# Attention with queries and keys turned by crossbar DMA transposes, the loop over batches written out, and the maxima copied by ScalarE

### What is the reference?

```python
def _L0_xattn_ref(x, ctx, pos_map, ctx_pos_map, Wq, Wkv, Wout, bout):
    ...
    q = (x @ Wq).reshape(b, n, N_HEADS, HEAD_DIM)
    k, v = jnp.split(ctx @ Wkv, 2, axis=-1)
    ...
    q = apply_axial_rope(q, pos_map)
    k = apply_axial_rope(k, ctx_pos_map)
    scale = 1.0 / np.sqrt(HEAD_DIM).astype(np.float32)
    logits = jnp.einsum('bqhd,bkhd->bhqk', q, k) * scale
    w = jax.nn.softmax(logits, axis=-1)
    attn = jnp.einsum('bhqk,bkhd->bqhd', w, v)
    attn = attn.reshape(b, n, N_HEADS * HEAD_DIM)
    return attn @ Wout + bout
...
x = x + _L0_xattn_ref(_layernorm(x, axis=-1), ctx_1024, fside_BxSx2_0, fside_BxSx2_0, ...)
x = x + _L0_ffn_ref(_layernorm(x, axis=-1), ...)
```

### What does the change do?

The transposes of keys and queries on TensorE and ScalarE's copies of their results are gone. In their place SyncE issues, in each period, one DMA transpose of the keys (step 1) and one of the queries (step 3) of batch `b+2`, and the four `kz` copies follow at step 5, each ahead of or behind the transfers of maxima that stand in the same order. `kz` and `qst` have three buffers instead of two and `kT` two instead of one; the scratch tiles `t1`, `t2`, `rot` and `raw_wsg` share memory. ScalarE copies the maxima at the odd steps, ahead of its exponential of that step. All loops over periods are written out.

```diff
-            for n in range(-3, 2):
-                period(Batch(n // 2, n % 2))
-            with eng.Fori(0, 5) as i:
-                for u in range(2):
-                    period(Batch(i, 2 + u))
-            for n in range(12, NB + 1):
-                period(Batch(n // 2, n % 2))
+            for n in range(-3, NB + 1):
+                period(Batch(n))
...
         def split(eng, m):
...
             for w in (1, 0):
                 eng.wait_ge(consts2, 6)
+                if m.n >= 2 and w:
+                    eng.wait_ge(kT_in[m.par], 16 * m.half)
+                if m.n >= 2 and not w:
+                    eng.wait_ge(qst_in[(m.n - 2) % 3], 16 * ((m.n - 2) // 3 + 1))
...
+            def turn_keys(m):
+
+                sp.wait_ge(tokst_ok, 2 * m.n + 1)
+                if m.n >= 2:
+                    sp.wait_ge(kz_in[(m.n - 2) % 3], 64 * ((m.n - 2) // 3 + 1))
+                sp.dma_start_transpose(kT[m.par][:, :, :], tokst[m.par][:, 1, :, :].rearrange("p h s -> p (h s)")).then_inc(kT_in[m.par], 16)
+
+            def turn_queries(m):
+
+                sp.wait_ge(tokst_ok, 2 * m.n + 2)
+                if m.n >= 3:
+                    sp.wait_ge(st_mm, QUADS * (m.n - 2))
+                sp.dma_start_transpose(qst[m.third][:, :, :], tokst[m.par][:, 0, :, :].rearrange("p h s -> p (h s)")).then_inc(qst_in[m.third], 16)
+
+            def place_keys(m):
+
+                if m.n < 3:
+                    sp.wait_ge(kz_zero, m.n + 1)
+                else:
+                    sp.wait_ge(st_mm, QUADS * (m.n - 2))
+                sp.wait_ge(kT_in[m.par], 16 * (m.half + 1))
+                for j in range(4):
+                    sp.dma_start(kz[m.third][32 * j:32 * j + 32, j, :, :],
+                                 kT[m.par][32 * j:32 * j + 32, :, :]).then_inc(kz_in[m.third], 16)
+
             def period(b):
-                m1, m4 = b + 1, b + 4
-                if inside(m1):
-
-
-                    if isinstance(b.n, int) and b.n < 1:
-                        sp.wait_ge(kz_zero, 2)
-                        sp.wait_ge(kT_ok, m1.n + 1)
-                    else:
-                        sp.wait_ge(exp_ok, QUADS * b.n)
-                    for j in range(4):
-                        sp.dma_start(kz[m1.par][32 * j:32 * j + 32, j, :, :],
-                                     kT[32 * j:32 * j + 32, :, :]).then_inc(kz_in[m1.par], 16)
+                m1, m2, m4 = b + 1, b + 2, b + 4
                 for g in (1, 3, 5, 7):
...
+                    if g == 1 and inside(m2):
+                        turn_keys(m2)
+                    if g == 3 and inside(m2):
+                        turn_queries(m2)
+                    if g == 5 and inside(m2):
+                        place_keys(m2)
...
+            def evac_max(m, half):
+                k = 4 * m.n + half
+                act.wait_ge(mxT_mm, k + 1)
+                at_least(act, mr_in[half % 2], 16 * (2 * m.n + half // 2))
+                act.copy(mxs[half % 2][:, :], SB[1][0:8, 0:P // 2].bitcast(F16)).then_inc(mxs_ok, 1)
...
                 for g in range(QUADS):
+                    if g % 2 == 1:
+                        who, half = (b, (g + 3) // 2) if g < 5 else (m1, (g - 5) // 2)
+                        if inside(who):
+                            evac_max(who, half)
...
-                    if g == 1 and inside(m1):
-                            at_least(act, qstT_mm, m1.n + 1)
-                            at_least(act, st_mm, QUADS * b.n)
-                            act.copy(qst[m1.par][:, :, :], M0[:, :].bitcast(F16).rearrange("p (q t) -> p q t", q=QUADS)).then_inc(qst_ok, 1)
...
-                    if g == 6 and inside(m2):
-                        at_least(act, kstT_mm, m2.n + 1)
-                        if inside(m1):
-                            act.wait_ge(kz_in[m1.par], 64 * (m1.half + 1))
-                        act.copy(kT[:, :, :], M1[:, :].bitcast(F16).rearrange("p (q t) -> p q t", q=QUADS)).then_inc(kT_ok, 1)
...
             def logits_q(m, u):
 
                 if u == 0:
-                    at_least(pe, qst_ok, m.n + 1)
-                    pe.wait_ge(kz_in[m.par], 64 * (m.half + 1))
+                    pe.wait_ge(qst_in[m.third], 16 * (m.turn + 1))
+                    pe.wait_ge(kz_in[m.third], 64 * (m.turn + 1))
...
-                    if g == 1 and inside(m1):
-                        transpose_q(m1)
...
-                    if g == 5 and inside(m2):
-                        transpose_k(m2)
```

More of the change, by code:

```diff
@@ L59, with __init__ @@
 class Batch:
-    def __init__(self, half, par):
-        self.half, self.par = half + par // 2, par % 2
-        self.n = 2 * self.half + self.par
+    def __init__(self, n):
+        self.n, self.half, self.par, self.third, self.turn = n, n // 2, n % 2, n % 3, n // 3
     def __add__(self, k):
-        return Batch(self.half, self.par + k) if k >= 0 or self.par + k >= 0 else Batch(self.half - 1, self.par + k + 2)
+        return Batch(self.n + k)
 def at_least(eng, sem, count):
-    if not isinstance(count, int) or count > 0:
+    if count > 0:
         eng.wait_ge(sem, count)
@@ L103, in __init__ @@
         self.first_in = sem("first_in")
-        self.pair_in = [sem(f"pair_in{n}") for n in range(RESIDENT)]
-        self.sem = sem
+        self.pair_in = {pair: sem(f"pair_in{pair}") for pair in range(RESIDENT, NPAIR)}
         self.w_gu = w_gu.rearrange("e (c p) f -> p e c f", p=P)
@@ L115, in more @@
         self.dn.append(memory[0:IH, gu:gu + dn].rearrange("p (e m n) -> p e m n", e=2, m=2))
-        self.pair_in.append(self.sem(f"pair_in{len(self.pair_in)}"))
     def load_first(self, eng, pair, part):
@@ L127, in load @@
         for e in range(2):
-            eng.dma_start(self.gu[place][:, e], self.w_gu[:, 2 * pair + e]).then_inc(self.pair_in[place], 16)
-        eng.dma_start(self.dn[place], self.w_dn[:, 2 * pair:2 * pair + 2]).then_inc(self.pair_in[place], 16)
+            eng.dma_start(self.gu[place][:, e], self.w_gu[:, 2 * pair + e]).then_inc(self.pair_in[pair], 16)
+        eng.dma_start(self.dn[place], self.w_dn[:, 2 * pair:2 * pair + 2]).then_inc(self.pair_in[pair], 16)
     def wait(self, eng, pair):
@@ L135, in wait @@
         else:
-            eng.wait_ge(self.pair_in[pair % len(self.gu)], 48)
+            eng.wait_ge(self.pair_in[pair], 48)
 class Ahead:
@@ L188, in attention @@
         xcT = [sb(f"xcT{i}", [P, 3, P]) for i in range(2)]
-        t1 = sb("t1", [P, 2 * D])
-        t2 = sb("t2", [P, 2 * D])
-        rot = sb("rot", [P, 2 * D])
+        turned = sb("turned", [P, 3, 2 * D])
+        t1, t2, rot = (turned[:, i, :] for i in range(3))
         tokst = [sb(f"tokst{i}", [P, 2, NH, SLOT], F16) for i in range(2)]
-        qst = [sb(f"qst{i}", [P, QUADS, P], F16) for i in range(2)]
-        kT = sb("kT", [P, QUADS, P], F16)
-        kz = [sb(f"kz{i}", [P, 4, QUADS, P], F16) for i in range(2)]
+        qst = [sb(f"qst{i}", [P, QUADS, P], F16) for i in range(3)]
+        kT = [sb(f"kT{i}", [P, QUADS, P], F16) for i in range(2)]
+        kz = [sb(f"kz{i}", [P, 4, QUADS, P], F16) for i in range(3)]
         V = [sb(f"V{i}", [P, NH * SLOT + SLOT]) for i in range(2)]
@@ L210, in attention @@
         turns = sb("turns", [P, 2, NB, 2, 2])
-        raw_wsg = sb("raw_wsg", [P, DK, 2 * SHARED])
+        raw_wsg = turned[:, :, :].rearrange("p a n -> p (a n)")[:, 0:DK * 2 * SHARED].rearrange("p (c n) -> p c n", c=DK)
         RC = sb("RC", [P, NB, 4, 2])
@@ L229, in attention @@
         rot_ok, hi_ok = ([sem(f"{n}_{w}") for w in "qk"] for n in ("rot_ok", "hi_ok"))
-        qstT_mm, kstT_mm, qst_ok, kT_ok = sem("qstT_mm"), sem("kstT_mm"), sem("qst_ok"), sem("kT_ok")
-        kz_in = [sem(f"kz_in{i}") for i in range(2)]
+        kT_in = [sem(f"kT_in{i}") for i in range(2)]
+        qst_in, kz_in = ([sem(f"{n}_in{i}") for i in range(3)] for n in ("qst", "kz"))
         v_mm, v_ok = sem("v_mm"), sem("v_ok")
@@ L241, in periods @@
         def periods(eng, period):
-            for n in range(-3, 2):
-                period(Batch(n // 2, n % 2))
-            with eng.Fori(0, 5) as i:
-                for u in range(2):
-                    period(Batch(i, 2 + u))
-            for n in range(12, NB + 1):
-                period(Batch(n // 2, n % 2))
+            for n in range(-3, NB + 1):
+                period(Batch(n))
         def inside(b, lo=0, hi=NB - 1):
-            return not isinstance(b.n, int) or lo <= b.n <= hi
+            return lo <= b.n <= hi
         def split(eng, m):
@@ L310, in period @@
                         sp.wait_ge(mxs_ok, k + 1)
-                        sp.dma_start(qst[who.par][MAXROW:P:SLOT, 2 * half:2 * half + 2, :],
+                        sp.dma_start(qst[who.third][MAXROW:P:SLOT, 2 * half:2 * half + 2, :],
                                      mxs[half % 2][:, :]).then_inc(mr_in[half % 2], 16)
@@ L348, in period @@
                     add_bias(b + 3)
-                    if isinstance(b.n, int) and b.n == -3:
-                        for i in range(2):
```

(37 more changed lines are left out.)

### What does the profiler show before the change?

The page is one execution under the profiler, slowest core; times in us unless marked ns, Lnnn a source line. Parts: engine busy times, 40 slices in busy tenths (PEclk is TensorE's granted clock), DMA queues, the critical chain, the costliest instruction groups (busy, mean ns, idle before and its releaser), DMA issues. The chain is left out here.

```text
span 390.8 us, 9518 instructions
## 1 busy us (share of the span) xinstructions
PE 325.1 (83%) x3094; PEld 217.2 (56%) x3094; DVE 241.2 (62%) x667; ACT 202.1 (52%) x390; POOL 146.9 (38%) x239
## 2 busy tenths in 40 slices
PE   0768999999999999999977387978998986999930
PEld 0436676767777776777655233454765753444420
DVE  4395778677677777778665445899741168444410
ACT  3236776767867777876766473643223432233310
POOL 4544443324444333444000400264588300444460
PEclk9986999999999999999999669999999899999985
DMA  7411104435444453533200033011133554933345
GB/s 180 150 34 36 30 20 136 113 107 145 120 120 125 111 141 109 142 106 93 61 22 2 14 133 129 1 29 54 55 92 91 164 166 142 304 60 38 47 47 215
DMA packets 33293, 37.93 MB, mean 97 GB/s; under 512 B 7808, under 2 KB 27568, under 8 KB 33200
## 3 DMA queue, kind: packets, MB, share of 16 engines
q1 hardware_dynamic: 22610, 22.03, 19.2%
q10 hardware_dynamic: 8030, 11.93, 10.5%
q0 software_dynamic: 2624, 3.61, 5.7%
HBM read 26.36 MB, written 8.96 MB: 90 GB/s over the span
## 5 line engine op out<-in xcount | busy, mean ns | idle before, releaser
L386 ACT ACTIVATE pw<-bank 128x512 f32<-128x512 f32 x128 | 76.7, 600 | 45.7 <-PE bank L617 34.8
L493 DVE TENSOR_REDUCE mx<-bank 128x4 f16<-128x512 f32 x128 | 87.2, 684 | 16.4 <-PE bank L593 15.8
L263 POOL TENSOR_TENSOR rot<-t 128x256 f32<-128x256 f32 x30 | 21.2, 726 | 93.1 <-DVE t L486 93.1
L606 PE MATMUL bank<-qst,kz 128*128 128x128 f16 x512 | 50.0, 221 | 4.1 <-DMA qst<-mxs 3.5
L593 PE MATMUL bank<-kz,qst 128*128 128x512 f16 x128 | 49.4, 387 | 1.8 <-issue 1.3
L606 PEld LDWEIGHTS bank<-qst,kz 128*128 128x128 f16 x512 | 37.4, 99 | 17.2 <-DMA qst<-mxs 6.3
L927 POOL DMA_INDIRECT acc<-ac,dst x16 | 23.6, 1472 | 43.4 <-ACT ac L1005 33.4
L617 PE MATMUL bank<-pw,V 128*32 128x128 f32 x1024 | 34.7, 276 | 0.0
L1253 PE MATMUL mbank<-hT,WSG 128*128 128x512 f16 (+1 forms) x144 | 32.0, 379 | 0.0
L617 PEld LDWEIGHTS bank<-pw,V 128*32 128x32 f32 x1024 | 25.9, 109 | 9.0 <-issue 6.8
L500 DVE COPY mxs<-bank 8x128 f16<-8x128 f16 x64 | 13.2, 207 | 23.6 <-PE bank L597 23.5
(11 more groups left out here) (195 smaller groups left out, 620.9 us busy)
## 6 DMA issues: line engine op xcount, KB each, us to landing
ring_gu<-in_L_ffn_w_gate_up ACTq DMA_DIRECT2D x20, 352.0 KB
kz<-kT SPq DMA_DIRECT2D x64, 64.0 KB, 2.0
ring_dn<-in_L_ffn_w_down ACTq DMA_DIRECT2D x10, 352.0 KB
ring_gu<-in_L_ffn_w_gate_up SPq DMA_DIRECT2D x8, 352.0 KB
X<-in_x SPq DMA_DIRECT2D x4, 512.0 KB, 7.3
table<-ac SPq DMA_DIRECT2D x8, 256.0 KB, 2.1
acc<-X SPq DMA_DIRECT2D x4, 512.0 KB, 3.1
out<-acc SPq DMA_DIRECT2D x4, 512.0 KB, 5.6
```

The costliest lines, as they stand in the source:

```text
L263: eng.tensor_tensor(rot[:, part], t1[:, part], t2[:, part], ALU.add).then_inc(rot_ok[w], 1)
L386: act.activation(pw[g % 4][:, :], STB[g % 2][:, :], ACT.Exp, scale=SCALE).then_inc(exp_ok, 1)
L493: dve.tensor_reduce(mx[u // 2 % 2][:, u % 2:8:2], SB[u % 2][:, :].rearrange("p (j t) -> p j t", j=4), axis=AX.X, op=ALU.max, negate=True). ...
L606: ins = pe.matmul(STB[g % 2][:, j * P:j * P + P], kz[m.par][:, j, g, :], qst[m.par][:, g, :], start=True, stop=True)
```

### What were the times without the change?

| what | value |
|---|---|
| time, median of 3 runs | 393.77 us (393.2 to 395.98) |
| span of the profiled execution | 390.8 us |
| TensorE busy | 325.1 us, 83% |
| VectorE busy | 241.2 us, 62% |
| ScalarE busy | 202.1 us, 52% |
| GpSimd busy | 146.9 us, 38% |
| instructions | 9518 |
| copy `qst<-bank` and copy `kT<-bank` on ScalarE, each | 1.01 us |
| copy `mxs<-bank` on VectorE | x64, 13.2 us |
| `kz<-kT`, 64 KB each, issue to landing | 2.0 us |

### What happened to the run time?

The kernel now needs 3.4% more time.

The changed kernel takes 408.13 us (median of 4, 402.41 to 408.88) against 394.29 us for the kernel before (393.2 to 395.98). The ratio is 1.0336, with an interval of 1.0265 to 1.0407: slower by about 3.4%. The profiled execution has a span of 406.3 us beside 390.8 us. Some executions of a kernel are over 1.5% longer than its fastest; the ratios leave them out, and where the profiled one was such an execution (maxima copied by VectorE, 425.8 us; key copies first, 419.6 us) only the ratio carries a size.

A forecast was written before the change was run, and what follows sets the result against it. TensorE was taken to set attention's pace (19.08 of 20 us busy). Some 20 us saved against 29 us of stalls on SyncE's queue lost about 9 us, giving 402 us, range 380 to 432; slower by over 1% had 0.49.

The forecast's parts named there:

- that TensorE is relieved, and what it waits for: Attention stage: sixteen transposes of queries and keys leave TensorE, near 1.2 us per batch; it waits for the maxima's transfer.
- the tight place: SyncE's queue: the maxima's transfer behind four key copies (2.46 us to issue) was called already tight, TensorE waiting 0.72 us.
- the saving of 19 to 20 us: TensorE in attention: about 0.61 us twice per batch for the removed transposes, over 16 batches some 19 to 20 us.
- the wait that the price was taken from: TensorE's wait for maxima issued at 128.71 behind the key copies, read as 0.72 us, until 131.72.
- two transposes of 256 KB per batch now stand ahead of two other transfers of maxima, and the key copies ahead of a third: SyncE's queue in attention: stalls of 0.7 to perhaps 2 us, taken as 0.9 us each, 32 of them costing 29 us.
- the 382 us of the other side: Attention: transposes land within a couple of microseconds, maxima come in time, saving mostly kept, about 382 us; faster by over 1%: 0.39.
- these copies count for little: ScalarE loses two copies of 1.01 us per batch and gains four of about 0.2 from VectorE; neither engine is the limit.

### Why was the prediction right in direction and size, and wrong in its cause?

The forecast was 402 us in a range of 380 to 432, with slower the likeliest; 408.13 us was measured, 3.4% slower than the kernel before. The main cause is a 352 KB weight load that, once TensorE's transposes are gone, is issued at nearly the same time as the 2 KB transfer of maxima that TensorE needs next. Moving that one load by one step took 2.2 of the 3.4% back.

**Right: that TensorE is relieved, and what it waits for.** In the two periods behind the ten with `ring_dn` loads the relief shows: they take 10.2 and 10.4 us instead of 10.7 and 11.5. The forecast named the maxima's transfer as the tight place, and TensorE's idle time for that transfer rose from 3.5 to 24.3 us.

**Oversized: the saving of 19 to 20 us.** The forecast added up the busy time of the transposes, about 0.61 us for each group of eight. But matmuls overlap in the trace. These are lines of the kernel before, from its timeline between 121.5 and 124 us:

```profile
121.79 0.23 PE L597 MATMUL bank<-identh,mx 128*128 128x128 f16 x1
...
122.45 0.62 PE L578 MATMUL bank<-identh,tokst 128*128 128x128 f16 x8 [0.19 <-DVE t L486]
...
122.54 0.54 SPq L311 DMA_DIRECT2D qst<-mxs  x1
...
122.91 0.39 PE L606 MATMUL bank<-qst,kz 128*128 128x128 f16 x4
...
123.50 0.34 ACTq L123 DMA_DIRECT2D ring_dn<-in_L_ffn_w_down  x1
```

The next matmul starts 0.46 us after the transposes of the keys, and 0.44 us after those of the queries (127.87 and 128.31 us). From these two an estimate is 0.9 us per batch, 14 to 15 us in all. The whole kernel's busy time of TensorE fell by 4.4 us (325.1 to 320.7), part of it being lost again to the lower clock. In two of the ten periods with loads the granted clock was 0.82 and 0.89; over all ten it was 0.96 instead of 1.00. The forecast had no term for the clock.

**Misread: the wait that the price was taken from.** The forecast said that TensorE waits 0.72 us for the transfer of maxima behind the key copies; the trace shows 0.48 us (at 131.72 us). The 0.9 us that it took for each of 32 transfers follows from no measured line.

**Failed: "two transposes of 256 KB per batch now stand ahead of two other transfers of maxima, and the key copies ahead of a third", 0.9 us for each of 32, 29 us in all.** With the transposes of 13 of the 16 batches left out the kernel took 407.99 us (ratio to the kernel before 1.0347, beside 1.0336 with them). With the key copies put back at the period's start it took 405.52 us (1.0342). Neither carries the loss. The transposes have a price, some 3 to 6 us with that load issued one step later (396.34 us and a ratio of 1.0118 with them, 393.88 us and 0.9969 without), but it shows only once the main cause is out of the way. So the 29 us came near the measured rise of 20.8 us by luck, and so did the forecast time: a saving that was too large and a cost put on the wrong transfers.

**The main cause: a weight load that now meets the transfer of maxima of step 5.** Each period has a transfer of maxima at steps 1, 3, 5 and 7 of 8, and in each of ten periods ScalarE's queue issues the 352 KB load `ring_dn` at step 6. In the kernel before, TensorE transposed the keys between steps 5 and 6. In the lines above its transpose of the maxima of step 5 starts at 121.79 us and its logits of step 6 at 122.91 us, 1.1 us later; ScalarE passed on to the load after them, 0.7 to 1.0 us behind the issue of the transfer of maxima, whose packets were through before the load's began. Without the transposes the logits follow after 0.5 us (130.86 and 131.36 us in the changed kernel), and the load is issued within 0.4 us of the transfer in six of the nine periods of batches 4 to 12. There the transfer, 2 KB, lands in 2.8 to 7.2 us; in the other three the load is 0.85 to 1.45 us behind, and the transfer lands in 2.4, 2.6 and 4.8 us (the last, like the one of 7.2 us, behind a transpose of the queries that itself took 7 us to land, where the median is 4.6). The median over batches 3 to 13 is 3.5 us instead of 1.8, and TensorE needs the maxima after about 2.5.

Two runs show it from both sides. In the changed kernel, that load issued at step 7 and nothing else changed gave 396.34 us (1.0118). In the kernel before with its loop written out, 391.19 us (0.9945), the load issued at step 5 gave 408.34 us (1.0381), with 17.6 us of waiting for maxima instead of 1.5. So this meeting takes at least 2.2 of the change's 3.4%, and about 4% in a kernel without one crossbar transpose. "At least", because the later load stands beside the next transfer of maxima, and 16.4 us of waiting for maxima were left.

How the packets pass one another is in the records of the run without transposes: the transfer's eight 256 B packets ran only at 92.0 to 93.0 us, amid the load's 2 KB packets, though the transfer was issued first, at 89.48 us. A transfer of maxima shows 5 increments of its semaphore and a `ring_dn` load 12, a `ring_gu` load 16. The Trainium skill, "DMA: Bandwidth & Descriptors", in the sections "Queues, rings and completion order" and "Why a DMA increments its semaphore by 16 and not by 1", has SP's and ACT's queues as rings on the same 16 engines, an engine changing rings only between packets, and a transfer running on the lowest-numbered k engines, k being the largest number up to 16 that divides the outer sizes of its source and its destination. By that rule the maxima (8 rows onto 4) run on 4 engines and `ring_dn`, 88 partitions, on 11 that include those 4; the 5 and 12 increments agree, with one more each for the rest that the sequencer adds. Which engines they are no run here shows.

**Missed: that TensorE's saving would be kept if the transposes were cheap (the 382 us of the other side).** With no transposes after batch 2 and the load one step later the kernel took 393.88 us (0.9969). The ten periods with loads still took 122.6 us, beside 114.0 in the kernel before with its loop written out, and the transfer of step 7, now the one beside the load and issued behind the four key copies, landed in 3.8 us, and 11.4 us of waiting for maxima were left. The saved time is there only in the two periods behind them (10.0 us each, beside 11.6 and 11.3).

**The other parts of the change.** The written-out loop is not a cost (391.19 us, 0.9945). ScalarE's copies of the maxima are a gain in this kernel: with VectorE's instead it took 426.07 us (1.0734). The forecast had said that these copies count for little, which was wrong as well. With VectorE's copies the load was issued within 0.6 us of the transfer in nine of nine periods, beside six of nine, so much of it may be the same meeting; this was not tested by itself. The key copies' new place cost nothing that could be seen with the load where it was; with the load moved it was not tested.

### What carries over to other kernels?

The landing time of a small transfer that the critical engine waits for depended here on what the other queue issued next to it (3.6 to 4.3 us with a large load 0.6 us ahead, at most 2.1 us with it 0.7 to 1.0 us behind). So before work is taken off an engine, look which background load its length kept away from that transfer, and move the load away from it, and from the next one, as the one-step move did here in part (tying it to the transfer by a wait was not tried). When a wait for a DMA appears, leave the suspected new traffic out in one run before it is blamed. Moving a prefetch by a step is a one-number experiment, and it should go with every change that shortens a period. And a saving is read from the start of one instruction to the start of the next, not from busy times that overlap.

### What did the runs show of the hardware that was not expected?

- A 2 KB transfer lands in 1.6 us when nothing is near it and in 3.6 to 4.3 us when a 352 KB load is issued 0.6 us ahead of it on the other queue, in all of nine periods. With a load issued 0.7 to 1.0 us behind it, it landed in at most 2.1 us. A `ring_gu` load issued 1.45 us ahead left it at 1.6 us in most periods of the run without transposes and with the later load.
- The crossbar transpose of 256 KB of 16-bit data from SBUF to SBUF took one issue of about 1.25 us and landed after 3.4 to 4.6 us. From 60 to 180 us SyncE's queue took 42.8% of the engines with 19 of them and 10.7% without, so one is (42.8 - 10.7)% of 120 us over 19, or 2.0 us of all 16 engines, some 130 GB/s (an estimate: the time of packets includes what they wait beside the weight loads). At the 2.96 MB that the same queue moved in 10.7% without them, 256 KB take 1.1 us. Behind the `ring` loads, from 191 to 208 us, the packets of one transpose add up to 1.4 us of 16 engines, some 190 GB/s, and it landed after 3.1 to 4.4 us. The Trainium skill, "Advanced Engine Details and Errata", section "X-Bar Transpose (TRN2)", says that transposes are as fast as regular DMAs and expects 350 to 400 GB/s; here both measurements are lower, and they decide.
- TensorE's granted clock fell to 0.50 (1.2 GHz, the lower of its two levels) during an idle stretch of 5.3 us, and was still there in the window from 84 to 86 us.
